# Attention heads: the last result's store ahead of the next loads, and accumulating transfers seven steps later

## What was changed

In SyncE's loop the store of the previous head's last turn is called before the loads of the head to come, where it was called after them. The step of a turn at which GpSimd issues the accumulating transfer goes from LAG + 5 = 9 to LAG + 12 = 16 (steps counted from the next turn's start); ScalarE's `take_out` stays at LAG.

```diff
-    TAKE_AT, ADD_AT = LAG, LAG + 5
+    TAKE_AT, ADD_AT = LAG, LAG + 12
...
             load(0)
             row(0, 0)
             for h in range(NHEAD):
+                if h:
+                    store(h * PAIRS - 1)
                 if h + 1 < NHEAD:
                     load(h + 1)
-                if h:
-                    store(h * PAIRS - 1)
                 row(h, 1)
                 store(h * PAIRS)
                 row(h, 2)
```

## The program it belongs to

```python
q = q + local_q                                        # B=4, 8 heads, N=2304, head width 48
attn = jax.nn.softmax(jnp.einsum('bhnd,bhmd->bhnm', q, k) * scale, axis=-1)
out = jnp.einsum('bhnm,bhmd->bhnd', attn, v)
out = out.transpose(0, 2, 1, 3).reshape(B, N, C)
out = out @ proj_w.T + proj_b
out = x_flat + out
```

## Where the time went without the edit

| what | value |
|---|---|
| median of 3 runs | 5307.3 us |
| the profiled execution, its own time | 5340.24 us |
| its span | 5338.5 us |
| busy over the span: PE, DVE, ACT, POOL | 91%, 74%, 72%, 33% |
| granted clock over the span | 0.965 |
| 2044.20 to 2058.00 us (inside a head): PE busy 13.80 us, granted clock | 1.00 |
| 2008.50 to 2022.10 us (behind a head's boundary): PE busy 10.54 us, granted clock | 0.87 |
| GpSimd's low parts (L841), first behind the boundary at 2010.00 us, fourth after it at | 2020.41 us |
| issue of a turn's store inside a head (L809, at 2031.09 and 2059.31 us) | 0.31 us |
| issue of the head's last store at the next boundary (2087.51 us) | 10.65 us |
| `v` load (1008 KB), median from issue to landing | 16.6 us |

### Its profile

One profiled execution on the slowest core, in us unless ns is written; L12 is line 12 of the kernel. 1 busy time (PEld: TensorE's weight loads), 2 busy tenths in 40 slices (PEclk: granted clock), 3 DMA queues, 4 the chain that ended last, 5 costly groups with the idle time before them and its releaser, 6 DMA issues. The chain is left out here.

```text
span 5338.5 us, 108322 instructions
## 1 busy us (share of the span) xinstructions
PE 4881.5 (91%) x40040; PEld 4459.6 (84%) x40040; DVE 3970.6 (74%) x6610; ACT 3826.8 (72%) x5470; POOL 1758.8 (33%) x1995
## 2 busy tenths in 40 slices
PE   7889989999999999999999999997768889999999
PEld 7879987888888888888888888886668888989898
DVE  4456649998999899989898989996545446565656
ACT  6755547998999899989898989996137753535353
POOL 0013334555555555555555555554000000000000
PEclk9989998999999999999999999998889999999999
DMA  4458864232323233332323232322654411111111
GB/s 132 126 155 294 282 232 77 40 61 45 58 48 56 51 52 55 52 54 50 57 47 60 47 59 45 62 39 57 200 170 123 124 37 41 41 47 35 54 28 49
DMA packets 473515, 445.88 MB, mean 84 GB/s; under 512 B 274753, under 2 KB 447297, under 8 KB 466465
## 3 DMA queue, kind: packets, MB, share of 16 engines
q1 hardware_dynamic: 439200, 391.76, 30.8%
q0 software_dynamic: 6144, 14.16, 2.1%
q10 hardware_dynamic: 27648, 33.04, 1.7%
HBM read 258.33 MB, written 180.19 MB: 82 GB/s over the span
## 5 line engine op out<-in xcount | busy, mean ns | idle before, releaser
L841 POOL TENSOR_TENSOR a_e_lo<-a_e_full,a_e_hi 128x320 fp32r<-128x320 f32 x1728 | 1531.2, 895 | 1218.7 <-DVE a_e_lo L894 977.0
L902 DVE TENSOR_REDUCE a_mx_part<-a_ps_m 128x2 f32<-128x768 f32 x1711 | 1635.9, 956 | 243.6 <-PE a_ps_m L948 236.9
L865 ACT ACTIVATE a_e_full<-a_ps_s 128x768 f32<-128x768 f32 x1728 | 1407.4, 814 | 265.2 <-PE a_ps_s L965 253.3
L867 ACT ACTIVATE a_e_hi<-a_ps_s 128x768 fp32r<-128x768 f32 x1728 | 1397.9, 809 | 0.0
L986 PE MATMUL a_ps_o<-a_e_hi,a_v 64*112 64x384 f32 x6912 | 1251.3, 347 | 103.7 <-POOL a_e_lo L841 80.4
L986 PE MATMUL a_ps_o<-a_e_lo,a_v 64*112 64x384 f32 x6912 | 1227.5, 338 | 2.2 <-issue 2.2
L894 DVE TENSOR_TENSOR a_e_lo<-a_e_full,a_e_hi 128x448 fp32r<-128x448 f32 x1728 | 1139.9, 660 | 13.4 <-ACT a_e_hi L867 8.9
L948 PE MATMUL a_ps_m<-a_k_hi,a_q_hi 48*128 48x384 f32 x3422 | 734.6, 417 | 77.0 <-DVE a_mx_part L902 52.2
L986 PEld LDWEIGHTS a_ps_o<-a_e_hi,a_v 64*112 64x112 f32 x6912 | 674.8, 175 | 153.7 <-issue 94.5
L986 PEld LDWEIGHTS a_ps_o<-a_e_lo,a_v 64*112 64x112 f32 x6912 | 667.8, 177 | 3.6 <-issue 2.5
L965 PE MATMUL a_ps_s<-a_q_hi,a_k_hi 49*128 49x384 f32 x3456 | 620.6, 343 | 2.0 <-DVE a_mx_part L902 2.0
(11 more groups left out here) (149 smaller groups left out, 7215.8 us busy)
## 6 DMA issues: line engine op xcount, KB each, us to landing
local<-c_res ACTq DMA_DIRECT2D x192, 168.0 KB, 2.3
v<-n_v SPq DMA_DIRECT2D x24, 1344.0 KB, 7.6
a_v<-v SPq DMA_DIRECT2D x32, 1008.0 KB, 16.6
a_k_hi<-k_hi SPq DMA_DIRECT2D x64, 432.0 KB, 6.7
a_k_lo<-k_lo SPq DMA_DIRECT2D x64, 432.0 KB, 12.8
c_band_raw<-in_taps SPq DMA_DIRECT2D x768, 24.0 KB, 2.0
c_x_raw<-in_x_conv SPq DMA_DIRECT2D x96, 144.0 KB, 2.2
n_xc<-in_x_tok SPq DMA_DIRECT2D x24, 576.0 KB, 6.7
```

Of the source, the lines that this page charges most:

```text
L841: pool.tensor_tensor(side(e_lo, e, mine), side(e_full, full(h, n), mine), f32(side(e_hi, e, mine)), ALU.subtract).then_inc(lo_pool, 1)
L865: act.activation(e_full[:, full(h, n)], ps_s[:, n % 2, :, 0:CHUNK], ACT.Exp, scale=float(HD) ** -0.5).then_inc(e_made, 1)
L867: act.activation(e_hi[:, e], ps_s[:, n % 2, :, 0:CHUNK], ACT.Exp, scale=float(HD) ** -0.5).then_inc(e_hi_made, 1)
L902: dve.tensor_reduce(mx_part[:, g % 2, :, i, piece:piece + 1], max_banks(number), AX.X, ALU.max).then_inc(m_free, 1)
```

## Forecast, written ahead of the run

The attention stage, with TensorE, VectorE and ScalarE nearly full, was taken as the bound. 8.4 us lost against 4.0 saved gave 4.4 us in each of 30 heads, about 130 us; taken a little lower: 5420 us, range 5330 to 5475.

## On the chip

Change in run time: +1.6%.

The changed kernel takes 5402.23 us (median of 4 runs, 5397.91 to 5404.24) against 5311.39 us for the kernel before (4 runs): ratio 1.0164, 95% interval 1.0152 to 1.0177. It is slower by 91 us, 1.6%.

What follows compares the result with a forecast made beforehand.

Steps and rivals of the forecast that it cites:

- What bounds it: Attention stage, 32 heads of 54 steps: TensorE, VectorE and ScalarE all nearly full, a step taking 1.49 us.
- What goes away: At a head's boundary, GpSimd's wait for the held store and TensorE's for GpSimd vanish, saving 4.0 us a head.
- The late start of the loads: At a head's boundary the loads begin about 8.8 us later, holding the next issue until some 20 us after the first load.
- the wait for the row: At step 18, start of a head's second third, TensorE waits about 7 us for the eight transfers of the maxima row.
- The clock: After TensorE's wait at the start of the second third, a lower clock loses some 1.4 us.
- The discount to 5420 us: A little less than about 130 us of loss taken, since the next boundary held its store 10.65 us.
- The other side: The row's small transfers are not held behind the value load: only the saving is left, near 5185 us; chance of faster 0.18.

## Looking back

### Why the prediction was right

**What bounds it, and the main cause.** The prediction was 5420 us, slower, from 5330 to 5475; the time is 5402.23 us. The loss is TensorE's wait for the row of maxima, which must stand before the first scores of a head's second turn, at step 18 of its 54. Moving the store ahead starts the nine loads of the next head later; the eight small transfers of that row come right behind them, and the first of the eight is held 9.75 us. TensorE waits 114.4 us for them in 28 waits between 1000 and 3600 us, where the kernel before shows no such wait. With that row called ahead of the loads, and all else of the change kept, the kernel took 5205.43 us: 197 us less. With the order of the store alone, and the accumulating transfer (in which GpSimd adds the low half of a turn's result in memory) at its old step, it took 5390.76 us; with the accumulating transfer alone moved, 5200.76 us. Either half takes the old stall at the boundary away (GpSimd waiting for the held store, and TensorE for GpSimd), so the two gains do not add up; the new order brings the row's wait with it, which costs more than the stall did.

**What goes away: right, a little large.** The prediction took 4.0 us a head for the stall at the boundary and its lower clock, 124 us in all. The accumulating transfer alone moved gave 117.5 us over 31 boundaries, 3.8 us each; the change with the row ahead of the loads gave 112.8 us, 3.6 us each.

**The late start of the loads: right.** It foresaw that the loads would begin about 8.8 us later and that whatever was issued next would be held until some 20 us after the first load. In the kernel before, the first load came 18.2 us ahead of VectorE's transpose of those maxima (1990.12 against 2008.29); in the kernel after it comes 9.3 us ahead of it (2012.86 against 2022.16), so 8.9 us later. The hold ended at 2032.14 us (2022.39 + 9.75), 19.3 us after that load. In every boundary shown here where something was held, of four kernels and with a store or a row behind the loads, it ended 18.8 to 20.1 us after the first load. The Trainium skill, in "Perfetto Trace Analysis", section "DMA Instruction — HWDGE (DVE, Sync)", says that a transfer's recorded time begins once its semaphores are met, and takes in the wait until the unit that makes the descriptors is free. The traces agree in that the issue time of a row transfer is 9.75 us right behind the value load and 0.65 us elsewhere; they do not show the unit, nor why the value load's own record is only 0.54 us.

**The term that was mis-sized: the wait for the row.** The prediction said about 7 us a head and 1.4 us of clock after it, 8.4 in all. The wait measured 4.1 us in the mean, 5.5 at the longest. Its sum began the eight issues at the end of the hold, some 20 us after the first load, and added the full 5.62 us and a landing of about 1.4 us, so that the row came 27 us after the first load. But the hold ended at 19.3 us, and the held issue is itself the first of the eight, so they were done 24.2 us after the first load (2037.01), and TensorE went on at 25.2 us (2038.02), about 1.9 us sooner. In that head TensorE also reached step 18 some 1.8 us later than seven steps of 1.49 us from step 11 at 2022.17 would have it (2034.36 against 2032.6), after a gap of 0.96 us just before for which the profile shows no cause; the prediction had left that open ("if nothing stalls before"). Taken off the 7 us, the two leave about 3.5, and the wait in this head was 3.66 us. The clock was the other way round: two slow steps cost 2.25 us (2.72 + 2.53 against twice 1.5), not 1.4. Together, 197 us over 30 heads is 6.6 us a head, against the 8.4 foreseen, so the net is 91 us and not 130. The discount to 5420 us, taken because one hold before had been shorter, covered some 17 of those 39 us. So the mechanism was right, and that the forecast came within 18 us is in part luck: the wait was taken too long and the clock's cost too small.

**The other side.** The way to a faster kernel was named as the row's transfers not being held, at 5185 us. That is what the kernel with the row ahead of the loads does, and it took 5205.43 us.

### What to carry to other kernels

Where one engine issues all transfers in program order, a large load delays what is issued after it, so moving an urgent store ahead of the loads only hands the delay to the next in line: look up what that is and when it is needed. Here asking for the result later, as the accumulating transfer at step 16 did, took the wait off by itself; reordering gained as much (112.8 us, with the later step kept) only when the small urgent transfers went ahead of the loads as well. When two edits come together, time each alone: here one alone gained 117.5 us and the other alone cost 72.5 us.

### What was not expected of the hardware

A transfer that isn't held at its issue can still land late. With only the value load moved behind the row, the eight small transfers were issued in 5.60 us, while the k and q loads were under way, and the row arrived 5.3 us after the last issue; the wait that was left is small (4.3 us in nine waits), because step 18 came just then. The Trainium skill, in "DMA: Bandwidth & Descriptors", section "Queues, rings and completion order", says that each DMA engine consumes a queue's descriptors in ring order; the 5.3 us agree with small transfers that stand behind large ones, but the views here do not show the order inside an engine.

The same page of the Trainium skill, in section "Issuing engines are not separate DMA queues", calls the time that an issue takes usually small beside the transfer. Here it is 0.39 us for the value load itself, but behind it and the k and q loads the next transfer was held 9.75 to 11.93 us at the boundaries shown, and still 6.45 us where it was issued 7 us after the value load. Whether the value load alone would hold it was not tried.

One difference stays open. With the store first and the accumulating transfer at step 9 the kernel took 5390.76 us (5390.40 to 5395.02), 11 us less than with it at step 16 (5402.23 us), though the kernel before ran 7 us higher beside the former (5318.25 against 5311.39 us). The wait for the row is the same in both. TensorE's gaps before the scores for which the profile shows no cause are 9.9 us in 6 times at step 16 and 1.2 us in 2 times at step 9. But each of them lies within 7 us ahead of a wait for the row, and such a wait can be the shorter for it (behind a gap of 2.97 us that ended at 1029.49 us it was 0.47 us), so the gaps cannot simply be added to the time. What makes them was not tried.
